# DLRM tower on one core: a tenth embedding table by one-hot products, with another order of loads and steps

**Trace summary.** How to read it: one execution, slowest core, us unless ns; L and a number is a source line. 1 busy time by engine, 2 the same in 40 slices (tenths; PEclk the granted TensorE clock), 3 DMA queues, 4 the chain that set the end, 5 groups by cost and what they waited for, 6 DMA issues and landing times.

```text
span 131.7 us, 3462 instructions
## 1 busy us (share of the span) xinstructions
PE 100.8 (77%) x1426; PEld 80.2 (61%) x1426; DVE 72.6 (55%) x186; ACT 72.8 (55%) x161; POOL 75.1 (57%) x76
## 2 busy tenths in 40 slices
PE   4939949989869697915244799879988983479992
PEld 4927728658648475814243477758766863368980
DVE  0284959977966969300546840786078502876022
ACT  4253369699578777441538931785178440882110
POOL 4778887788887988777787878777740000000000
PEclk9985999999999999996867779999999999955999
DMA  4899857768777639999941212122120000000000
GB/s 60 184 268 223 198 154 169 140 200 194 115 226 170 183 98 215 116 86 303 305 132 42 60 45 60 45 65 60 45 60 5 0 0 5 7 0 7 0 0 1
DMA packets 6916, 13.98 MB, mean 106 GB/s; under 512 B 1742, under 2 KB 3639, under 8 KB 6876
## 3 DMA queue, kind: packets, MB, share of 16 engines
q1 hardware_dynamic: 4724, 9.30, 29.9%
q0 software_dynamic: 2176, 4.46, 15.4%
HBM read 13.75 MB, written 0.00 MB: 104 GB/s over the span
## 4 chain that ended last, share of the span: by engine, by line
PE 35%; POOL 28%; issue 15%; DMA 11%; DVE 7%; ACT 3%; ACTq 0%
POOL gathered L348 28%; PE dot_span L604 9%; DMA gathered<-tbl,idx 9%; DVE pairs L281 6%; PE h_bank L545 5%; PE h_bank L549 5%; PE h_bank L546 5%; PE ht_bank L649 3%; PE slot_bank L584 2%; DMA idx<-ids 1%; PE ht_bank L662 1%; PE ht_bank L630 1%; ACT w_hi L432 1%; ACT pairs_hi L427 1%; PE slot_bank L549 1%
## 5 line engine op out<-in xcount | busy, mean ns | idle before, releaser
L348 POOL DMA_INDIRECT gathered<-tbl,idx x68 | 74.2, 1091 | 21.5 <-issue 20.1
L281 DVE COPY pairs<-dot_span 26x112 f32<-26x112 f32 (+1 forms) x72 | 18.2, 253 | 26.3 <-PE dot_span L604 25.3
L471 DVE TENSOR_SCALAR one_hot<-hot_ids_b,row_numbers 125x512 fp32r<-125x512 int16 x67 | 27.4, 480 | 5.8 <-DMA hot_ids_b<-hot_ids 5.8
L417 ACT ACTIVATE pairs<-dot_span 26x112 f32<-26x112 f32 (+1 forms) x72 | 17.8, 247 | 12.2 <-PE dot_span L604 11.4
L604 PE MATMUL dot_span<-combined_t 128*26 128x26 f32 x1024 | 13.6, 200 | 9.9 <-issue 9.7
L569 PE MATMUL h_bank<-one_hot,table_hi 125*128 125x512 f32 x42 | 18.1, 432 | 4.0 <-DVE table_lo L455 2.2
L604 PEld LDWEIGHTS dot_span<-combined_t 128*26 128x26 f32 x1024 | 11.7, 112 | 12.7 <-issue 12.1
L571 PE MATMUL h_bank<-one_hot,table_lo 125*128 125x512 f32 x42 | 17.4, 414 | 0.0
L569 PE MATMUL ht_bank<-one_hot,table_hi 125*128 125x512 f32 x34 | 14.0, 411 | 4.3 <-ACT one_hot L378 4.3
L410 ACT ACTIVATE combined_t<-slot_bank 128x512 f32<-128x512 f32 (+2 forms) x24 | 11.8, 510 | 9.4 <-PE slot_bank L584 9.3
L455 DVE TENSOR_TENSOR table_lo<-arrivals,table_hi 125x1024 fp32r<-125x1024 f32 (+2 forms) x10 | 11.6, 1171 | 9.7 <-ACT table_hi L361 7.3
(11 more groups left out here) (56 smaller groups left out, 115.2 us busy)
## 6 DMA issues: line engine op xcount, KB each, us to landing
arrivals<-tbl SPq DMA_DIRECT2D x7, 448.0 KB
arrivals<-w_pairs SPq DMA_DIRECT2D x7, 256.0 KB, 11.7
hot_ids_b<-hot_ids SPq DMA_DIRECT2D x9, 125.0 KB
arrivals<-tbl SPq DMA_DIRECT2D x2, 560.0 KB
gathered<-tbl,idx POOLq DMA_INDIRECT x68, 4.6
w_sb<-w SPq DMA_DIRECT2D x1, 512.0 KB, 16.6
arrivals<-tbl SPq DMA_DIRECT2D x7, 52.0 KB
pairs<-x_rows SPq DMA_DIRECT2D x4, 84.0 KB
```

What stands on the lines that cost most here:

```text
L281: last = copy(pairs[q * QUAD:q * QUAD + COLS, t, :, j * QUAD + k0:j * QUAD + k1], src)
L348: pool.indirect_dma_start(gathered[:, t % GATHER_RING, n, :], None, tables[GATHERED[n]], bass.IndirectOffsetOnAxis(ap=idx[:, at:at + 1], a ...
L417: move_dots(lambda d, a: act.activation(d, a, ACT.Copy), i, m, (2, 3)).then_inc(moved_act, 1)
L471: dve.tensor_scalar(one_hot[:, n % HOT_RING, :], hot_ids_b[:, i % IDB_RING, :], row_numbers[CHUNKS[i]][:, c:c + 1], None, ALU.is_equal).th ...
```

**Old kernel.**

| | us |
|---|---|
| device time, median of 3 runs (lowest, highest) | 132.44 (131.88, 132.49) |
| the profiled execution, its own time | 133.56 |
| its span | 131.7 |
| TensorE busy (matmul) | 100.8 |
| VectorE busy / ScalarE busy | 72.6 / 72.8 |
| GpSimd busy (gathers) | 75.1 |
| TensorE idle before L604 (dots), nearly all put down to "issue" | 9.9 |

**Computes.**

```python
# 512 batch rows; 26 tables of 128 columns: one of 125000 rows, 7 of 12500,
# 11 of 1250 and 7 of 1000
e = stack([tbl_f[ids[:, f]] for f in range(26)], axis=1)     # (512, 26, 128)
combined = concatenate([e, r_dense_x[:, None, :]], axis=1)   # (512, 27, 128)
z = einsum('bfd,bgd->bfg', combined, combined)[:, triu_i, triu_j]   # (512, 351)
h = concatenate([z, r_dense_x], axis=1)                      # (512, 479)
h = maximum(h @ W_top1 + b_top1, 0)                          # (512, 512)
h = maximum(h @ W_top2 + b_top2, 0)                          # (512, 256)
y = h @ W_top3                                               # (512, 1)
```

**Change tried.** One more table of 1250 rows goes from the gathers to the one-hot products (ten tables; 16 gathers per tile, 64 in all). The seven pieces of the layer 1 weights are each loaded only when the piece two before has landed, and the dense rows are loaded behind them, w2, b2 and w3 last. The dots of tiles 0 and 1 both stand ahead of layer 1 of tile 0, layer 2 of tiles 0 and 1 ahead of the dots of tile 2, and layer 2 of tile 2 ahead of the dots of tile 3. Layer 2 adds its bias by a one-row product on TensorE, so VectorE's separate addition goes.

```diff
@@ -32,7 +32,7 @@
 HALF = H1 // 2
 ROWS = [125000, 1000, 1250, 1250, 1250, 1250, 12500, 1000, 12500, 12500, 12500, 12500, 1000,
         1250, 1250, 12500, 12500, 1000, 1000, 12500, 1250, 1250, 1000, 1000, 1250, 1250]
-ONE_HOT = [1, 7, 12, 17, 18, 22, 23, 2, 3]
+ONE_HOT = [1, 7, 12, 17, 18, 22, 23, 2, 3, 4]
 GATHERED = [f for f in range(FEATURES) if f not in ONE_HOT]
 ORDER = GATHERED + ONE_HOT + [DENSE]
 N_HOT, N_GATHERED = len(ONE_HOT), len(GATHERED)
@@ -46,7 +46,7 @@
 BANK = 512
 
 
-GROUPS = [(0, 4), (4, 8), (8, 12), (12, 14), (14, 16), (16, N_GATHERED)]
+GROUPS = [(0, 4), (4, 8), (8, 12), (12, 14), (14, 15), (15, N_GATHERED)]
 SPANS = [[(0, 16), (16, 32)]] * (TILES - 1) + [[(0, 16), (16, 24), (24, 32)]]
 SPAN_BANKS = 4
 HOT_RING, TABLE_RING, IDB_RING, GATHER_RING = 8, 2, 3, 2
@@ -60,7 +60,7 @@
 X_ROWS = SPARE - 1
 
 
-W_PLACES = [5, 6, 3, 4, 0, 1, 2]
+W_PLACES = [5, 6, 0, 1, 2, 3, 4]
 L1_PARTS = [(0, 1), (1, 3), (3, 5), (5, QCOLS)]
 
 
@@ -96,6 +96,12 @@
 
     def weights(c):
         return [("weights_hi", c), ("weights_lo", c)]
+
+    def layer1(t, beside):
+        for n in range(len(L1_PARTS)):
+            steps.append(("layer1", t, n))
+            for step in beside[n]:
+                take(1) if step == "take" else steps.append(step)
 
     def dots(t, beside):
 
@@ -107,37 +113,34 @@
 
     for i in range(N_HOT):
         steps.append(("hot", i))
-
         if i == 3:
             steps.append(("x_slot", 0))
         steps.append(("hot_slot", i))
         take(1 if i >= 1 else 0)
+
+    dots(0, [[], []])
+    steps.extend(weights(0) + weights(1))
     take(1)
-    steps.append(("pads", 0))
-    dots(0, [weights(0) + weights(1), ["take"] + weights(2) + weights(3)])
-    steps.extend(weights(4) + weights(5) + weights(6))
+    dots(1, [weights(2), weights(3)])
+    steps.extend(weights(4) + weights(5))
+    layer1(0, [[], [], weights(6), []])
+    steps.extend([("turn", 0)])
     take(1)
-    steps.extend([("layer1", 0, 0), ("layer1", 0, 1)])
+    steps.append(("layer2", 0))
+    layer1(1, [["take"], ["take"], [], []])
+    steps.append(("turn", 1))
     take(1)
-    steps.extend([("layer1", 0, 2), ("layer1", 0, 3)])
-    dots(1, [[("turn", 0), "take"], []])
-    steps.append(("layer2", 0))
-    take(1)
-    steps.extend([("layer1", 1, 0), ("layer1", 1, 1)])
-    take(1)
-    steps.extend([("layer1", 1, 2), ("layer1", 1, 3)])
-    dots(2, [[("turn", 1), "take"], []])
     steps.append(("layer2", 1))
     take(1)
-    steps.extend([("layer1", 2, 0), ("layer1", 2, 1)])
+    dots(2, [[], []])
     take(1)
-    steps.append(("layer1", 2, 2))
+    layer1(2, [[], [], ["take"], []])
+    steps.append(("turn", 2))
     take(1)
-    steps.append(("layer1", 2, 3))
-    take(2)
-    steps.append(("turn", 2))
+    steps.append(("layer2", 2))
+    take(len(transposes))
     dots(3, [[], [], []])
-    return steps + [("layer2", 2), ("last_layer1", 0), ("last_layer1", 1), ("last_turn", 0), ("last_bias", 0),
+    return steps + [("last_layer1", 0), ("last_layer1", 1), ("last_turn", 0), ("last_bias", 0),
                     ("last_turn", 1), ("last_layer2", 0), ("last_layer2", 1), ("y_rows", 0)]
 
 
@@ -184,11 +187,10 @@
         w1_hi = sb("w1_hi", [P, QCOLS, H1], f32r)
         w1_lo = sb("w1_lo", [P, QCOLS, H1], f32r)
         w2_sb = sb("w2_sb", [P, H1 // P, H2])
-        b2_b = sb("b2_b", [P, H2])
+        b2_row = sb("b2_row", [1, H2])
         w3_b = sb("w3_b", [P, H2])
         h1 = sb("h1", [P, 2, H1])
         h1_t = sb("h1_t", [P, 2, H1])
-        h2 = sb("h2", [P, H2])
         h2_w3 = sb("h2_w3", [P, H2])
         y = sb("y", [P, TILES])
         y_rows = sb("y_rows", [TILES, P])
@@ -228,7 +230,7 @@
         moved_dve, moved_act = sem("moved_dve"), sem("moved_act")
         pairs_hi_done, pairs_lo_done = sem("pairs_hi_done"), sem("pairs_lo_done")
         h1_full, h1_done, h1t_full, h1t_done = sem("h1_full"), sem("h1_done"), sem("h1t_full"), sem("h1t_done")
-        h2_full, h2_done, y_done = sem("h2_full"), sem("h2_done"), sem("y_done")
+        h2_full, y_done = sem("h2_full"), sem("y_done")
         one_done = sem("one_done")
         y_turned, y_rows_done = sem("y_turned"), sem("y_rows_done")
 
@@ -301,28 +303,30 @@
                     sp.dma_start(table_raw[lo:hi, i % TABLE_RING, 0:n], src[lo:hi, :]
                                  ).then_inc(table_in[i % TABLE_RING], 16)
 
-            for i in range(TABLE_RING):
+            for i in range(N_HOT):
                 load_hot(i)
-            sp.dma_start(x_t[:], dense_t).then_inc(x_in, 16)
-            for i in range(TABLE_RING, N_HOT):
-                load_hot(i)
+                if i == TABLE_RING:
+                    sp.dma_start(x_t[:], dense_t).then_inc(x_in, 16)
 
             def load_weights(chunks):
+
                 for c in chunks:
+                    if c >= 2:
+                        sp.wait_ge(w1_in[c - 2], 16)
                     sp.dma_start(w1_raw[:, W_PLACES[c], :], w_pairs[:, c * H1:(c + 1) * H1]).then_inc(w1_in[c], 16)
 
             sp.wait_ge(table_in[(N_HOT - 1) % TABLE_RING], 32 * ((N_HOT - 1) // TABLE_RING + 1))
             load_weights([0, 1])
-            for q in range(QUADS):
-                sp.dma_start(pairs[(q + 1) * QUAD - SPARE:(q + 1) * QUAD], x_rows[q]).then_inc(x_rows_in, 16)
             sp.wait_ge(table_lo_done, tables_split(N_HOT - 1))
             load_weights([2, 3])
             sp.wait_ge(table_lo_done, tables_split(N_HOT))
             load_weights([4, 5, 6])
+            for q in range(QUADS):
+                sp.dma_start(pairs[(q + 1) * QUAD - SPARE:(q + 1) * QUAD], x_rows[q]).then_inc(x_rows_in, 16)
+            sp.wait_ge(w1_in[QCOLS - 1], 16)
             sp.dma_start(w2_sb[:], w2.rearrange("(c p) n -> p c n", p=P)).then_inc(w2_in, 16)
-            sp.dma_start(b2_b[:], b2.partition_broadcast(P).rearrange("p o n -> p (o n)")).then_inc(b2_in, 16)
+            sp.dma_start(b2_row[:], b2).then_inc(b2_in, 16)
             sp.dma_start(w3_b[:], w3.partition_broadcast(P).rearrange("p o n -> p (o n)")).then_inc(w3_in, 16)
-
             sp.wait_ge(y_rows_done, 1)
             sp.dma_start(out.rearrange("(t p) o -> t (p o)", p=P), y_rows[:]).then_inc(y_out, 16)
             sp.wait_ge(y_out, 16)
@@ -456,6 +460,7 @@
                                       table_hi[:, i % TABLE_RING, lo:hi].bitcast(f32),
                                       ALU.subtract).then_inc(table_lo_done, 1)
 
+            dve.memset(one[:], 1.0).then_inc(one_done, 1)
             dve.wait_ge(rows_numbered, len(row_numbers))
             for step in STEPS:
                 kind, i = step[0], step[1]
@@ -485,10 +490,6 @@
                         dve.tensor_tensor(pairs_lo[:, i % 2, lo:hi, :], pairs[:, i, lo:hi, :],
                                           pairs_hi[:, i % 2, lo:hi, :].bitcast(f32),
                                           ALU.subtract).then_inc(pairs_lo_done, 1)
-                elif kind == "pads":
-
-
-                    dve.memset(one[:], 1.0).then_inc(one_done, 1)
                 elif kind == "weights_lo":
 
                     dve.wait_ge(w1_hi_done, i + 1)
@@ -503,14 +504,11 @@
                 elif kind == "layer2":
 
                     if i == 0:
-                        dve.wait_ge(b2_in, 16)
                         dve.wait_ge(w3_in, 16)
                     dve.wait_ge(h2_full, i + 1)
                     if i >= 1:
                         dve.wait_ge(y_done, i)
-                    dve.tensor_tensor(h2[:], ht_bank[:, 0:H2], b2_b[:], ALU.add).then_inc(h2_done, 1)
-                    dve.wait_ge(h2_done, i + 1)
-                    dve.scalar_tensor_tensor(out=h2_w3[:], in0=h2[:], scalar=0.0, in1=w3_b[:], op0=ALU.max,
+                    dve.scalar_tensor_tensor(out=h2_w3[:], in0=ht_bank[:, 0:H2], scalar=0.0, in1=w3_b[:], op0=ALU.max,
                                              op1=ALU.mult, accum_out=y[:, i:i + 1]).then_inc(y_done, 1)
                 elif kind == "last_turn":
 
@@ -625,7 +623,7 @@
 
                     pe.wait_ge(h1_done, i + 1)
                     if i >= 1:
-                        pe.wait_ge(h2_done, i)
+                        pe.wait_ge(y_done, i)
                     for c in range(H1 // P):
                         last = pe.transpose(ht_bank[:, c * P:(c + 1) * P], h1[:, i % 2, c * P:(c + 1) * P], ident[:])
                     last.then_inc(h1t_full, 1)
@@ -644,17 +642,18 @@
                 elif kind == "layer2":
                     if i == 0:
                         pe.wait_ge(w2_in, 16)
+                        pe.wait_ge(b2_in, 16)
+                        pe.wait_ge(one_done, 1)
                     pe.wait_ge(h1t_done, i + 1)
+                    pe.matmul(ht_bank[:, 0:H2], one[:], b2_row[:], start=True, stop=False)
                     for c in range(H1 // P):
                         last = pe.matmul(ht_bank[:, 0:H2], h1_t[:, i % 2, c * P:(c + 1) * P], w2_sb[:, c, :],
-                                         start=(c == 0), stop=(c == H1 // P - 1))
```

(7 more changed lines are left out.)

**Outcome.** Slower: a run takes 13.5% more time than it did.

The changed kernel takes 150.37 us (median; 149.3 to 152.54) against 132.16 us (131.81 to 132.49) for the kernel before, runs of both taken together: ratio 1.1351, 95% interval 1.1254 to 1.1449. It is 18 us slower. The profiled execution took 149.7 us, with a span of 147.9 us.

What follows compares the result with a forecast made beforehand. TensorE was taken to bound the kernel wherever the change acts. The terms 2 + 1 + 5 - 3 gave plus 5 us on 132.44 us, so 137.4 us, range 133.0 to 141.0 us.

Steps and rivals of the forecast that it cites:

- Layers without cover: Turns and layers 2 wait 0.7 us each for copies, layer 1 of tile 2 for a move; plus 5 us.
- A higher clock and a saved addition: A higher clock behind fewer waits and layer 2's separate bias addition saved return some 3 us together.
- Dots of two tiles in a row: Dots of tiles 0 and 1: three stops, about 10 us against 4.16, less 2.5 us at layer 1; plus 1 us.
- The tenth table: Ahead of the first dots: 6.1 us added, less 4.09 us gather wait, plus 1 us copy wait; taken plus 2 us.
- About even: Layer 2 of tile 2, moved ahead of the last dots, no longer covers the last move; about no net change.

**Why the prediction was wrong.**

The main cause is the new order of steps. The order alone, on the kernel before, took 148.52 us, 13.4% more, which is the whole loss; with the old order put back the changed kernel, with its tenth table, paced weights, late dense rows and bias product, lost only 2.3% (its two shortest executions took 133.32 and 134.61 us). Within the order the traces put most of the loss where the dots of the next tile no longer stand beside the layers of the last one, between the dots of tile 1 and those of the last tile. The direction was forecast. The size was not, 5 us forecast and 18 measured, and the time lies above the range of 133.0 to 141.0 us.

The span is told in four stretches: up to the first dots; up to the end of the dots of tile 1 and layer 1 of tile 0; up to the dots of the last tile; and the rest. The whole change moved them by 0.7 + 3.1 + 14.7 - 2.3 = 16.2 us, the new order alone by -2.9 + 5.0 + 12.5 - 0.2 = 14.4 us.

- Layers without cover (forecast plus 5 us) is the step that failed, by its size and by what it counted. Between the dots of tile 1 and those of the last tile TensorE needed 37.6 us instead of 22.9 us, plus 14.7 us; 12.5 us with the order alone. The forecast counted waits only: four to five of 0.7 us for copies, and one for a span's move. Those came about as forecast: three turns waited 0.69 us each, three layers 2 waited 0.44, 0.56 and 0.35 us, and the move 1.77 us, 5.2 us together. All idle time in the stretch is 8.9 us against 2.3 us before, plus 6.6 us; the rest of it is a stop of 2.27 us and three waits for copies of transposed rows. What the forecast put at nothing is TensorE's work: its busy time in the stretch rose by 8.1 us, while it fell by 2.3 us in the stretch before and by 2.6 us in the one behind. Work that had filled gaps elsewhere now stands here at its full length: layer 2 of tile 2 with its bias product and waits (the stretch was 4.2 us shorter with it moved back), the turn of tile 0 (0.66 us) and ten more transposes. From the end of layer 1 of tile 1 to the start of that of tile 2 the time went from 7.6 to 13.6 us, from the end of layer 1 of tile 2 to the last dots from 1.3 to 8.0 us. With the later half of the order put back, the stretch fell to 26.5 us and the clock in it was 1.00; the kernel took 142.16 us in the median, 138.59 us at best.
- A higher clock and a saved addition (forecast minus 3 us) had the wrong sign. The granted clock of the same stretch went from 1.00 to 0.91, low in the two parts where TensorE now waits (0.87 and 0.78) and 1.00 in the rest. The eight products of layer 2 of tile 2 took 3.52 us, where the same eight took 1.99 us earlier in the same execution. A mean of 0.91 over 37.6 us is some 6.8 us at the lower level of 1.2 GHz, so by an estimate from these figures it cost at most 3.4 us there. The bias product costs 0.6 us or so each time; with the old order no loss from it is seen (22.5 us for the stretch).
- Dots of two tiles in a row (forecast plus 1 us): the second stretch grew by 3.1 us, 27.6 against 24.5 us, and by 5.0 us with the order alone. The forecast's own terms, 10 us of stops less the 4.16 us of before and less 2.5 us, give 3.3 us and not 1; that this is near the measured 3.1 us is luck. Three stops of TensorE for which the profile shows no cause ("issue"), 10 us together, were forecast inside these dots. They were small (1.01, 1.50 and 1.22 us), and a stop of 7.59 us stood ahead of the dots of tile 1 that was not foreseen: ScalarE held the copy of the last transposed group behind a split that waited for the dense rows. With the transposes moved ahead of the dots of tile 0, that stop went, but 6.9 us of stops by issue came in the same dots and only about 3 us were saved (146.3 us). With the dense rows loaded early the stop fell to 4.64 us, but the dots of tile 0 stopped for 4.7 us instead of 1.5 us, and no time was saved (149.13 us).
- The tenth table (forecast plus 2 us) was priced too low. The first dots start only 0.7 us later, at 62.0 against 61.3 us, but that is two changes in one: with nine tables the new order alone starts them at 58.4 us, as it takes away a wait of 4.09 us for a gather, and the table with its loads takes 3.6 us of that back. The forecast's own terms, 6.1 - 4.09 + 1, give 3 us. With the later loads and the bias product the table costs about 3 us of device time under the old order.
- "About even" for layer 2 of tile 2 held for the last stretch, where the new order alone won 0.2 us; the 2.3 us won with the whole change came with stops in the last dots of 2.16 us in place of 4.81 us. But the price stood further up. With this layer 2 alone put back the kernel took 146.65 us, 10.2% more than before instead of 13.5%.

What stays open: how the loss divides between the earlier and the later half of the order (the later half is worth 11.1 us in one trace and 6 to 9 us by the device times); how much of it is the lower clock; what a kernel without the stops by issue would take; and how the 2.3% under the old order divide between the tenth table, the loads and the bias. No run settles any of these.

**What to carry to other kernels.**

When one list of steps orders several engines, a step of an engine that is not the bottleneck holds back everything behind it in its own queue: for each step moved forward, ask what the other engines have ahead of the copy that it needs. Price the loss of interleaving by the whole stretch: the waits that open (6.6 us here) plus the full length of the work that had filled waits elsewhere (most of 8.1 us here), and not by the waits alone. Taking away one wait ahead of a long run of small products can be paid back inside the run, so judge it by the end of the stretch.

**What the runs showed of the hardware.**

- Stops in long runs of small products follow a count of instructions. Each product is two instructions, a weight load and a matmul. Within an unbroken run a second stop comes 127 or 128 products behind the first and lasts 1.6 to 2.8 us; the first comes after 98 to 242 products. Behind the stop of 7.59 us, and behind 1.01 us ahead of the dots of tile 0, some 240 products ran with none. The Trainium skill, "Runtime: NRT & Kernel Launch", section "Instruction fetch mechanics", says that instructions are refilled in blocks of 256 and that crossing a block is mostly hidden. The spacing agrees, 254 to 256 instructions; if the stops are this refill, it is not hidden in these dots.
- The traces tie these stops to transfers of instructions. In the eight traces 38 stops put down to issue lie inside dots, and every one of them ends 1.2 to 2.2 us after a transfer of 16 KB on the queue that the profile calls `instruction` has landed. In the kernel before, TensorE stood from 113.29 to 116.12 us, and such a transfer ran from 113.62 to 114.69 us, with one other packet moving on all queues in that time; with the transposes moved ahead it stood from 67.72 to 70.85 us, and the transfer ran from 67.07 to 68.87 us. No run took the transfers away, so this is a match in time and not an experiment.
- Dense rows in four loads of 84 KB onto 24 partitions, with other loads in flight, landed 10.3 us after their last issue (63.18 to 73.50 us), where a piece of the weights of 256 KB on 128 partitions landed in 3.0 us in the median. Each weight piece, when it was issued only after the piece two before had landed, took 3.0 us, against 11.7 us when the seven were issued in a row. What made the dense rows slow was not tried.
